# Sink attention with unpadded keys on two row halves of the array, one sink step per block, and the projection in the products part

**Trace summary.** One profiled execution on the slowest core, in us unless ns is written; L12 is line 12 of the kernel. 1 busy time (PEld: TensorE's weight loads), 2 busy tenths in 40 slices (PEclk: granted clock), 3 DMA queues, 4 the chain that ended last, 5 costly groups with the idle time before them and its releaser, 6 DMA issues. The chain is left out here.

```text
span 1795.8 us, 35794 instructions
## 1 busy us (share of the span) xinstructions
PE 1265.5 (70%) x10707; PEld 939.2 (52%) x10708; DVE 1287.4 (72%) x3488; ACT 840.4 (47%) x2089; POOL 623.0 (35%) x694
## 2 busy tenths in 40 slices
PE   3698989894378707878787865698989893578600
PEld 1485848583166504646464642485858583366400
DVE  4988889995745438878887755989898985655322
ACT  1474747472345305656565531465657472444200
POOL 1503030300177557373734002403030300377475
PEclk9899999995599958989898977899999995599855
DMA  4400000000043701000000000000000000034722
GB/s 115 162 2 2 2 2 2 1 2 24 9 98 98 77 25 26 12 23 12 23 12 12 1 1 1 1 2 2 2 2 2 1 2 24 24 97 101 60 53 65
DMA packets 59911, 53.10 MB, mean 30 GB/s; under 512 B 13426, under 2 KB 51956, under 8 KB 59764
## 3 DMA queue, kind: packets, MB, share of 16 engines
q0 software_dynamic: 10240, 20.99, 7.4%
q1 hardware_dynamic: 47588, 29.16, 5.5%
q10 hardware_dynamic: 1936, 1.07, 0.2%
HBM read 33.36 MB, written 15.73 MB: 27 GB/s over the span
## 5 line engine op out<-in xcount | busy, mean ns | idle before, releaser
L633 ACT ACTIVATE f_probs<-bank,f_neg_max 128x256 f32<-128x256 f32 (+1 forms) x512 | 200.2, 444 | 108.2 <-DVE f_neg_max L496 107.4
L579 POOL TENSOR_TENSOR f_rope_a<-f_rope_a,f_rope_b 128x512 f32<-128x512 f32 x48 | 67.7, 1410 | 468.9 <-DVE f_rope_b L458 468.9
L1108 POOL DMA_INDIRECT f_tile_rows<-rows,f_tile_tokens x192 | 183.6, 956 | 51.6 <-issue 49.6
L771 PE MATMUL bank<-const,f_probs 128*128 128x128 f32 x896 | 150.9, 286 | 34.2 <-ACT f_probs L633 34.0
L507 DVE TENSOR_TENSOR f_p_low<-bank,f_p_high 128x512 f16<-128x512 f32 (+1 forms) x256 | 158.5, 619 | 13.4 <-ACT f_p_high L648 13.2
L494 DVE TENSOR_REDUCE f_neg_max<-bank 128x2 f32<-128x512 f32 (+1 forms) x256 | 157.3, 615 | 6.2 <-issue 6.2
L1192 DVE COPY f_tile_actT<-bank 128x128 f32<-128x128 f32 x192 | 56.0, 291 | 139.1 <-PE bank L1156 137.0
L648 ACT ACTIVATE f_p_high<-bank 128x512 f16<-128x512 f32 (+1 forms) x256 | 139.7, 546 | 23.7 <-PE bank L771 22.4
L790 PE MATMUL bank<-f_v_low,f_p_high 128*128 128x65 f16 x896 | 109.6, 195 | 36.7 <-DVE f_p_low L507 35.9
L1151 PE MATMUL bank<-w_up,f_tile_rowsT 128*128 x384 | 134.7, 435 | 0.0
L757 PE MATMUL bank<-f_k_high,f_q_high 128*128 128x256 f16 (+1 forms) x512 | 134.0, 266 | 0.0
(11 more groups left out here) (298 smaller groups left out, 3753.4 us busy)
## 6 DMA issues: line engine op xcount, KB each, us to landing
expert_rows<-f_tile_y SPq DMA_DIRECT2D x192, 64.0 KB
w_up<-in_L_ffn_W_up SPq DMA_DIRECT2D x2, 2048.0 KB, 11.9
f_tile_rows<-rows,f_tile_tokens POOLq DMA_INDIRECT x192, 2.6
rows<-f_rms_rows SPq DMA_DIRECT2D x8, 256.0 KB, 2.6
l_own_a<-l_dup SPq DMA_DIRECT2D x16, 128.0 KB, 2.4
l_fetched_rows<-expert_rows,l_slots POOLq DMA_INDIRECT x64, 2.5
f_c_rows<-expert_rows,route_slot POOLq DMA_INDIRECT x64, 2.5
out_dram<-x SPq DMA_DIRECT2D x1, 1024.0 KB, 5.1
```

Of the source, the lines that this page charges most:

```text
L633: last = act.activation(probs[:, n % 2, h, 0:w], scores[n % 3][:, h * w:(h + 1) * w], ACT.Exp, bias=neg[:, blk, col:col + 1])
L771: last = pe.transpose(turned[n % 2][:, at:at + P], probs[:, n % 2, h, j * P:(j + 1) * P], ident)
L1108: pool.indirect_dma_start(out=rows[:, j, :], out_offset=None, in_=g.rows_dram, in_offset=bass.IndirectOffsetOnAxis(ap=idx[:, j:j + 1], axi ...
```

**Old kernel.**

| | before |
|---|---|
| median of 3 runs | 1797.43 us (1797.26 to 1799.36) |
| profiled execution: own time, span | 1797.55 us, 1795.8 us |
| granted TensorE clock, mean | 0.863 |
| busy PE, DVE | 1265.5 us (70%), 1287.4 us (72%) |
| busy ACT, POOL | 840.4 us (47%), 623.0 us (35%) |

**Computes.**

```python
H, KV, DH = 16, 4, 64
h = rmsnorm(x, attn_norm_w)
q, k, v = split(h @ qkv_w + qkv_b)          # 16 query heads, 4 key and value heads of 64
q, k = apply_rope(q), apply_rope(k)
logits = einsum('bhqd,bhkd->bhqk', q, repeat(k, 4)) / sqrt(DH)
logits = where((j > i) | (i - j > 128), -inf, logits)
lse = logsumexp(logits)
attn = exp(logits - logaddexp(lse, attn_sink))   # one sink value per head joins the denominator
x = x + (attn @ repeat(v, 4)) @ proj_w + proj_b
```

**Change tried.**

- k is stored unpadded: one 128-row chunk holds two key heads. A score step now makes two pairs at once; their matmuls take 64 rows each, the upper and lower half of the array in turn, into two banks. There are four score banks in place of three, and one bank for the product with v in place of two.
- A score step is issued ahead of the transposes of an odd pair n, once that pair's exponentials are done, where single score steps stood behind the transposes.
- The row maximum is no longer joined with the sink in each pair. Once a block, two exponentials of 16 heads each give the sink's and the row's scale. The product with v is copied out unscaled (`take`); GpSimd scales a whole block into y.
- All transposes of y and all projections move to the products part of the next batch; those of the last batch stand behind its pairs.
- v's bias comes in by a matmul with a row of ones. All low halves of q and k move to GpSimd. The zeroing of k goes.

```diff
-        scores = g.bank[0:3]
-        turned = g.bank[3:5]
-        av = g.bank[5:7]
-        misc = g.bank[7]
+        scores = g.bank[0:4]
+        turned = g.bank[4:6]
+        av, misc = g.bank[6], g.bank[7]
...
+        TURNS = {1: (0,), 2: (1,), 3: (2,), 4: (3,), 5: (4,), 6: (5,), 7: (6,), 8: (7,)}
+        PROJECTS = {3: 0, 5: 1, 7: 2, 9: 3}
...
 # DVE, row_max(n) and what takes the product with v
-                        link(dve.tensor_reduce(at, scores[n % 3][...], AX.X, ALU.max, negate=True))
-                        dve.tensor_tensor(at, at, g.neg_sink[...], ALU.min).then_inc(maxed, 1)
-                        if half: ...   # sinks = neg - neg_sink
+                        dve.tensor_reduce(at, scores[n % 4][...], AX.X, ALU.max, negate=True).then_inc(maxed, 1)
-                    def heads_out(m):   # den = sum + sinks, reciprocal, y = av * den
+                    def take(m):
+                        dve.wait_ge(mixed, b * NP + 2 * m + 2)
...
+                        dve.tensor_copy(raw[:, blk % 2, 4 * k:4 * k + 4, :],
+                                        av[:, 0:4 * VW].rearrange("p (h e) -> p h e", e=VW)).then_inc(taken, 1)
+                    def sink_terms(blk):
+                        link(dve.tensor_tensor(den[:, :], neg[:, blk, :], g.row[:, a:z], ALU.add))
+                        dve.tensor_scalar(sink_args[:, i, 0, :], den[:, :], 0.0, None, ALU.min)
+                        dve.tensor_scalar(sink_args[:, i, 1, :], den[:, :], -1.0, 0.0, ALU.mult, ALU.min).then_inc(sinks_set, 1)
+                    def scales(blk):
+                        link(dve.tensor_tensor(den[:, :], raw[:, i, :, DH], shrink, ALU.mult))
+                        link(dve.tensor_tensor(den[:, :], den[:, :], sink, ALU.add))
+                        link(dve.reciprocal(den[:, :], den[:, :]))
+                        dve.tensor_tensor(scale[:, i, :], den[:, :], shrink, ALU.mult).then_inc(scaled, 1)
 # GpSimd
+                def low(b, k):
+                    pool.wait_ge(rope_rounded, b * NCH + k + 1)
...
+                    pool.tensor_tensor(part, rope_a[:, k % ROPES, :], high, ALU.subtract).then_inc(lowered, 1)
+                def scale_heads(b):
+                    for blk in range(BPS):
+                        pool.wait_ge(scaled, b * BPS + blk + 1)
+                        pool.tensor_tensor(y[:, blk, :, :], raw[:, blk % 2, :, 0:DH],
+                                           scale[...].broadcast_to([P, HEADS, DH]), ALU.mult).then_inc(y_ready, 1)
 # PE, products(b, tail)
+                            pe.matmul(v_banks[h][...], one_row[:, :], c.row_bv[...], start=True, stop=False)
...
+                            for j in TURNS.get(k, ()):
+                                turn_y(tail, j)
+                            if k in PROJECTS:
+                                project(tail, PROJECTS[k])
 # PE, score(m) makes pairs 2m and 2m+1
+                        banks = scores[2 * m % 4:2 * m % 4 + 2]
+                        for bank in banks:
+                            pe.matmul(bank[:, 0:2 * w], ident_bf, mask, start=True, stop=False)
                         for h in range(2):
                             for i, (q, kk) in enumerate(((q_low, k_high), (q_high, k_low), (q_high, k_high))):
-                                last = pe.matmul(bank[:, h * w:(h + 1) * w], q[:, 2 * k + h, blk * P:(blk + 1) * P],
-                                                 kk[:, kv, (blk + 1) * P - w:(blk + 1) * P], start=False, stop=h == 1 and i == 2)
+                                for half, bank in enumerate(banks):
+                                    rows = slice(half * DH, (half + 1) * DH)
+                                    last = pe.matmul(bank[:, h * w:(h + 1) * w], q[rows, 2 * k + h, blk * P:(blk + 1) * P],
+                                                     kk[rows, k // 2, (blk + 1) * P - w:(blk + 1) * P], start=False, stop=h == 1 and i == 2)
...
-                    for n in range(3):
-                        score(n)
+                    score(0)
+                    score(1)
                     for n in range(NP + 1):
+                        if n < NP and n % 2 and n // 2 + 2 < NM:
+                            pe.wait_ge(probed, b * NP + n + 1)
+                            score(n // 2 + 2)
                         if n < NP:
                             turn(n)
-                        if n + 3 < NP:
-                            score(n + 3)
...
                         if n >= 1:
                             mix(n - 1)
-                        if m >= 0 and n < NP: ...   # turn_y, project
...
                 pairs(NB - 1, True)
-                for j in (2 * BPS - 2, 2 * BPS - 1):
+                for j in range(2 * BPS):
                     turn_y(NB - 1, j)
-                project(NB - 1, BPS - 1)
+                    if j % 2:
+                        project(NB - 1, j // 2)
```

More of the change, by code:

```diff
@@ L356, in sink_attention @@
         q_low = sb("q_low", [P, QCH, SEQ], F16)
-        k_high = sb("k_high", [P, KVH, SEQ], F16)
-        k_low = sb("k_low", [P, KVH, SEQ], F16)
+        k_high = sb("k_high", [P, NCH - QCH, SEQ], F16)
+        k_low = sb("k_low", [P, NCH - QCH, SEQ], F16)
         rope_a = sb("rope_a", [P, ROPES, SEQ])
         rope_b = sb("rope_b", [P, ROPES, SEQ])
-        v = sb("v", [P, BPS, KVH, VW])
+        one_row = sb("one_row", [1, P])
         probs = sb("probs", [P, 2, 2, 2 * P])
@@ L368, in sink_attention @@
         neg = sb("neg_max", [P, BPS, HEADS])
-        sinks = sb("sinks", [P, BPS, HEADS])
-        den = sb("den", [P, 2, 4])
-        y = sb("y", [P, 2, HEADS, DH])
+        sink_args = sb("sink_args", [P, 2, 2, HEADS])
+        sink_exps = sb("sink_exps", [P, 2, 2, HEADS])
+        den = sb("den", [P, HEADS])
+        scale = sb("scale", [P, 2, HEADS])
+        raw = sb("raw", [P, 2, HEADS, VW])
+        y = sb("y", [P, BPS, HEADS, DH])
         yT = sb("yT", [P, QCH, P])
-        scores = g.bank[0:3]
-        turned = g.bank[3:5]
-        av = g.bank[5:7]
-        misc = g.bank[7]
+        scores = g.bank[0:4]
+        turned = g.bank[4:6]
+        av, misc = g.bank[6], g.bank[7]
         c = g.c
@@ L393, in sink_attention @@
         p_turned, p_rounded, p_parted = S(tag + "_p_turned"), S(tag + "_p_rounded"), S(tag + "_p_parted")
-        mixed, sink_sum, sinks_exp, y_ready = S(tag + "_mixed"), S(tag + "_sink_sum"), S(tag + "_sinks"), S(tag + "_y")
+        mixed, taken, sinks_set, sinks_exp = S(tag + "_mixed"), S(tag + "_taken"), S(tag + "_sinks_set"), S(tag + "_sinks")
+        scaled, y_ready = S(tag + "_scaled"), S(tag + "_y")
         y_turned, yT_ready, projected, added = S(tag + "_y_turned"), S(tag + "_yT"), S(tag + "_proj"), S(tag + "_added")
-        chain, zeroed = S(tag + "_chain"), S(tag + "_zeroed")
+        chain = S(tag + "_chain")
         centred, u_made = S(tag + "_centred"), S(tag + "_u_made")
[L398 to L405, removed]
+        qk_banks = (scores[0:2], scores[2:4])
+        v_banks = turned
+        NM = NP // 2
+        NEXT_NORM, NEXT_TURN = 1, 4
+        VALUES_MADE, VALUES_LOW = (3, 5), (5, 7)
         VECTOR_SUMS = (0, 1, 7, 9)
-        CHAIN = 64
+        TURNS = {1: (0,), 2: (1,), 3: (2,), 4: (3,), 5: (4,), 6: (5,), 7: (6,), 8: (7,)}
+        PROJECTS = {3: 0, 5: 1, 7: 2, 9: 3}
+        CHAIN = 4 * BPS
         def keys(blk):
@@ L415, in _ @@
             def _(dve):
-                dve.memset(v[:, :, :, DH:VW], 1.0)
+                dve.memset(v_high[:, :, :, DH:VW], 1.0).then_inc(ones, 1)
+                dve.memset(v_low[:, :, :, DH:VW], 0.0).then_inc(ones, 1)
+                dve.memset(one_row[:, :], 1.0).then_inc(ones, 1)
                 def rows_norm(b):
@@ L426, in rows_norm, with add_proj @@
                                       g.stat.rr[:, blks].unsqueeze(2).broadcast_to([P, BPS, D]), ALU.mult).then_inc(normed, 1)
-                def add_proj(b, blk):
-                    if blk == 0:
+                def add_proj(b, first):
+                    if first:
                         dve.wait_ge(u_made, 3)
[L432 to L441, removed]
+                    dve.wait_ge(projected, b * BPS + BPS)
+                    at = g.u[:, bass.DynSlice(b * BPS, BPS), :]
+                    dve.tensor_tensor(at, misc[:, :].rearrange("p (i d) -> p i d", d=D), at, ALU.add).then_inc(added, 1)
                 def rope(b, tail):
@@ L446, in rope @@
                         dve.wait_ge(qk_made, b * NCH + k + 1)
[L447 to L454, removed]
+                        if k >= ROPES:
+                            dve.wait_ge(lowered, b * NCH + k - ROPES + 1)
                         ba, bb = qk_banks[k % 2]
@@ L466, in rope @@
                             dve.tensor_tensor(at, at, rope_b[:, k % ROPES, :], ALU.add).then_inc(rope_summed, 1)
[L467 to L477, removed]
+                        if k in VALUES_LOW:
+                            h = VALUES_LOW.index(k)
+                            dve.wait_ge(v_rounded, b * 2 + h + 1)
```

(164 more changed lines are left out.)

30 lines of the change are left out of this document (8 added, 22 removed).

**Effect.** The edit cost 2.4% of the run time.

| | before | after |
|---|---|---|
| median | 1797.35 us | 1840.78 us (1835.36 to 1843.41) |
| ratio to before, 95% interval | | 1.0237 (1.0211 to 1.0263) |
| profiled execution: own time, span | 1797.55, 1795.8 us | 1839.82, 1838.0 us |
| busy PE, DVE | 1265.5, 1287.4 us | 1242.5, 1158.0 us |
| granted TensorE clock, mean | 0.863 | 0.868 |

What follows compares the result with a forecast made beforehand. Before, PE and DVE near their limit; after, a loop through each odd pair, and PE with its copy chain in the products part. Terms -56 + 30 + 24 - 8 = -10 us gave 1787 us, range 1748 to 1835 us.

Steps and rivals of the forecast that it cites:

- The pairs: Pairs of all batches: predicted to gain 7 us per batch, 56 us over eight batches.
- Its starting point: Pairs before the change: taken as about 62 us for 32 pairs in a batch, 1.9 us each.
- The loop: Pairs: an odd pair's score burst, transposes, rounding, low half and product with v in sequence, 1.75 to 1.8 us a pair.
- Switching between the whole and the halved array: Score steps on PE: an estimated 0.3 us taken off the 0.66 us saved if the row halves overlap.
- The products part: Six later products parts: 27.4 to about 32 us, bound by PE and its copy chain; 5 us each, 30 us lost.
- The end of each half: Last batch of each half: three more blocks of y's work with nothing to hide beside, about 4 us each, 24 us lost.
- The first products parts and the zeroing: First products part of each half gains some 3 us from keys' low halves leaving DVE; with the zeroing gone, 8 us less.
- The way to the other side: Score bursts: row halves don't overlap, longer blocks' loop gains about 0.33 us a pair, ending near 1850 us; slower had 0.37.

**Why the prediction missed: PE waited for ACT's order, not for its work.**

**What the change cost.** The kernel went from 1797.35 to 1840.78 us, +43 us, and the main cause is ACT's order of work in the six products parts that follow a batch of pairs. These parts grew from 26.7 to 40.1 us each, 80.5 us in all; 5.4 us of the 13.4 us a part are y's work, which was forecast, and 8.0 us are ACT's order. With ACT's copy of the turned y put ahead of its wait for the rotary sum, and nothing else changed, the kernel took 1789.89 us and these parts 32.1 us each: 48 us, more than the whole loss, came back. Of these, 37 us are PE's waits for the copies and an estimated 9 us clock that was not granted to it in these parts (0.91 to 1.00, against 1.00 with the copies first). It is then 0.23% faster than the kernel before, which took 1795.08 us beside it (ratio 0.9977, 0.9965 to 0.9988).

**The pairs, said to gain 56 us over eight batches: the sum right, partly by luck.** They gained 57.9 us, 7.2 us a batch on average. But five of the eight gained 6.1 to 6.4 us and one 7.1 us, and the first batch of each half 9.0 and 10.4 us, which nothing in the forecast said. Its starting point was also low: in the batch that it read, the pairs before took 64.8 us, 2.0 us each, not 62 us and 1.9 us. The row halves of the array work at once: twelve score matmuls start two by two, 0.11 us between the twos, where each took 0.11 us alone. The loop forecast at 1.75 to 1.8 us a pair runs at 1.82 us in the three longer blocks of a batch, from row maximum to row maximum, where it was 2.01 us. That a loop of latencies bounds the pairs after the change, and no engine, showed when the transposes of y and the projections of all but the last block were put back into them: PE had been busy only 26.5 of 32 us there, yet the pairs grew by 8.8 us a batch, to 2.02 us a pair in the longer blocks, and the kernel took 1802.06 us. All pairs together then took 532.9 us, against 526.4 us before the change. So without the removal of y's work nothing of the gain is left, for all that the row halves overlap; what that removal alone would give in the kernel before was not tried. Switching between the whole and the halved array, put at 0.3 us a step, shows as 0.1 us ahead of the score products (0.31 us from mask to first product, where it was 0.21 us) and at most 0.1 us behind them.

**The products part, said to go from 27.4 to about 32 us: this step failed.** The forecast, a part bound by PE and by its chain of copies at about 32 us, was right for PE, which is busy 31 us in it at the full clock, and wrong for the copies. I took each copy to follow its transposes. In the program it stood behind the rounding of a chunk, which waits for that chunk's matmuls, two DVE products and a sum on DVE or GpSimd. PE waited 2.79, 1.83 and 1.84 us a part for copies that could have been made. The part took 40.1 us; with the copies first it took the 32.1 us of the forecast, and the kernel as a whole came within 3 us of the forecast 1787 us. Cutting each projection from eight matmuls to one took 5.6 us off a part on average (2.7 to 8.6 us, one run) and left the first wait at 2.79 us: work and waits add up.

**The end of each half, said to cost 24 us for both by three more blocks of y's work in each: 23.8 us.** But only 15.5 us came off when these blocks' work was put back into the pairs, 2.6 us a block and not 4 us. Where the other 8.3 us come from stays open, and that the sum agrees is luck in part.

**The first products parts and the zeroing, said to give 8 us: 2.7 us.** Why so little came stays open; the 3 to 4 us by which the pairs of these same batches gained more than the others may be part of it.

**The way to the other side** (row halves that don't overlap, 1850 us) is refuted as a cause: the trace of the change shows the overlap, and with all products of one half issued before those of the other the kernel took 1873.74 us (one run). That the 1850 us lay near the measured time was a coincidence.

**What to carry to other kernels.**

Work that is moved beside another stage must be followed on every in-order engine that it passes, not only on the one with the most to do: write down what each queue waits for just ahead of the moved instruction, since a copy of 0.6 us behind the wrong wait cost 2.8 us of PE. Where short work from one stream feeds an engine that another stream also needs, put it ahead of the wait for the slower stream. And before filling an engine's idle time, see whether a loop of latencies runs through that engine: work inside such a loop lengthens it although the engine isn't full.

**What the runs showed of the hardware.**

Two float16 matmuls of 64 rows on different row halves start 3 to 4 ns apart, and the next two follow 0.11 us later, as single ones did before, with the weight loads between them. The Trainium skill says of matmuls with fewer than 128 rows, in slices of 32 rows that each have their own row group, that they run concurrently with starts at most 4 ns apart (TensorE: Matmul & The Clock Gate, the section "Why this matters for your kernels"); this trace agrees for halves of 64 rows, with 195.330 and 195.334 us.

With all six matmuls of one half issued before those of the other, the lower half's first started at 306.367 us and the upper half's fourth at 306.468 us, though it stands three places earlier in the program. (Which half a matmul is on follows from the distance of the starts, 0.11 us on each.) Starts on the two halves are not in program order.

The waits also go with a loss of clock. In the kernel before, with the copies first, and with y's work in the pairs, all six products parts had the full clock, 1.00. In the changed kernel, where PE waits 6.5 us a part, they had 0.91 to 1.00, and with one row half after the other 0.84 to 0.96. In this last run the 2.80 us wait at 131 us was followed by 0.68, 0.50 and 0.54 in three stretches of 4 us, the 1.2 GHz level where 2.4 GHz was granted before, and that products part took 45.8 us. In other parts the same wait left the clock at 1.00. The windows view of these stretches, with the busy us of PE, PEld, DVE, ACT and POOL, then the granted clock and the DMA:

```profile
133.00:137.00 4.00, 3.50 (x8) 1.30 (x8) 0.61 (x1) 1.56 (x3) 2.38 (x2) 0.68 0.00 0
137.00:141.00 4.00, 4.00 (x8) 1.99 (x8) 1.41 (x2) 0.63 (x1) 2.35 (x2) 0.50 0.00 0
141.00:145.00 4.00, 4.00 (x22) 4.00 (x21) 0.00 (x0) 0.60 (x1) 0.02 (x1) 0.54 0.00 0
```

This is much of why the six products parts of that kernel differ, from 39.3 to 45.8 us, and those of the changed kernel from 37.9 to 42.1 us, while with the copies first they lie between 31.5 and 32.6 us. Not all of it is clock: the changed kernel's shortest part (37.9 us) and one of 40.2 us both had 1.00.
